# An interference stage with three products in every step, and sums of weights formed by accumulating transfers

### What is the reference?

```python
# r_x [1024, 2048]; e [1024, 4, 4] is gathered from four tables by ids
sr = enc(r_x, er_...); si = enc(r_x, ei_...)   # matmul, layer norm, gelu, matmul -> [B, 4, 512]
# attention of 8 heads over the 4 tokens, by magnitudes of complex scores -> attn_r, attn_i
R = einsum('bnd,ned->bne', attn_r, int_Wr) - einsum('bnd,ned->bne', attn_i, int_Wi)
I = einsum('bnd,ned->bne', attn_r, int_Wi) + einsum('bnd,ned->bne', attn_i, int_Wr)
phase = arctan2(Ii * Rj - Ri * Ij, Ri * Rj + Ii * Ij)
f = cos(phase) * strength[..., None]
sup_r = einsum('bijd,bjd->bd', f, R); sup_i = einsum('bijd,bjd->bd', f, I)   # then both over their norm
mr = sup_r @ Mr.T - sup_i @ Mi.T; mi = sup_r @ Mi.T + sup_i @ Mr.T
z = gelu(_ln(sqrt(mr**2 + mi**2) @ post_W.T + post_b))
h = relu(concat([z, r_x], 1) @ W_top1 + b_top1); h = relu(h @ W_top2 + b_top2); y = h @ W_top3
```

### Which lines change?

Steps 6 and 7 run by three products like the others; the copies of the imaginary part (`imaginary_late`) and ScalarE's copy of the result (`products_out`) go, and with them `interfere_by_four`. VectorE sums the weights only of steps 0 and 1. For steps 2 to 7 GpSimd issues a plain transfer of Wr into the place of the sum and, once that has landed, a second transfer that adds Wi to it; those of steps 6 and 7 use places that earlier steps free, and are issued between GpSimd's markings of zeros. One of the last splits of the projection's weights moves behind the third softmax on ScalarE and into the fourth on VectorE. The first quarter of the top layer's weights gets a place of its own and is loaded earlier, and the fillers are ordered by bank (`x_order`) and spread differently: 8, 6, 3, 1, 1, 2, 8 and 3 in place of 8, 5, 2, 2, 2, 10 and 3. The diff, cut:

```diff
...
                 sums_last = sb("w_sums_last", [P, 2, HALF], F32, same)
-                im_late = sb("im_and_minus_im", [P, 2, DT, DH], F32, same)
+                top_first = sb("top_first", [P, DT, D], F32, same)
             sup_t = sb("sup_t", [P, 3, DT, P], F32, late)
...
         x_home = sums_mid[:, 0:1, :]
-        top_homes = (a_sum, a_im)
+        top_homes = (top_first, a_im)
         def sum_of(s):
             if s < 2:
                 return (sup[:, :, :].rearrange("p j c -> p (j c)"), squares[:, :, :, :].rearrange("p h j c -> p (h j c)"))[s]
+            if s >= 6:
+                return (sums_mid[:, 1, :], sum_of(1))[s - 6]
             return sums_mid[:, s - 2, :] if s < 4 else sums_last[:, s - 4, :]
...
-                sp.wait_ge(S["products_done"], FOUR_FROM)
+                sp.wait_ge(S["products_done"], 2 * N if m else N)
                 sp.dma_start(top_homes[m].rearrange("p k c -> p (k c)"), w_plain[2 + m]).then_inc(top_loaded[m], 16)
...
             pool.dma_start(post_b[:, :], rows_in).then_inc(S["rows_loaded"], 16)
+            def begin_sum(s):
+                pool.dma_start(sum_of(s), w_plain[INT - TX + 2 + s][:, 0:HALF]).then_inc(sum_begun[s - 2], 16)
+
+            def add_to_sum(s):
+                pool.wait_ge(sum_begun[s - 2], 16)
+                pool.dma_start(sum_of(s), w_plain[INT - TX + 2 + s][:, HALF:UNIT], accum_op=ALU.add).then_inc(sum_added[s - 2], 16)
+
+            for s in range(2, 6):
+                begin_sum(s)
+            for s in range(2, 6):
+                add_to_sum(s)
             for s in range(2 * N):
+                if s == 2:
+                    pool.wait_ge(S["products_done"], 2)
+                    begin_sum(7)
+                if s == 3:
+                    add_to_sum(7)
+                if s == 4:
+                    pool.wait_ge(S["products_done"], N)
+                    begin_sum(6)
+                if s == 5:
+                    add_to_sum(6)
                 mark_zeros(s)
...
                     query_key_out(ft, idx)
-                    if idx % 2:
+                    if (ft, idx) in ((2, 1), (2, 3)):
...
             softmax_exp(2)
+            split_ahead(1)
             for t in range(4):
...
             for s in range(2 * N):
-                if s < FOUR_FROM:
-                    shared_out(s)
-                else:
-                    products_out(s)
+                shared_out(s)
                 phasor(s)
-                if s < 2:
-                    for mt in (2 * s, 2 * s + 1):
-                        imaginary_late(mt)
             lengths(0)
...
                 if s == SUP_AFTER:
+                    interfere(s)
+                if s == SUP_AFTER:
                     a = c.step(dve.tensor_tensor(products, *both(sin), ALU.mult))
-                    for part in range(2):
-                        terms(0, part)
+                    terms(0, 0)
                 if s is not None:
...
                 if s == SUP_AFTER:
+                    terms(0, 1)
                     for part in range(2):
                         add_pairs(0, part)
                     for part in range(2):
                         add_terms(0, part)
+                    interfere(s + 1)
                 if s is not None:
...
             extract(3, (2, 3))
-            softmax(3, lambda: o_low(2), lambda: o_low(3))
+            softmax(3, lambda: (o_low(2), split_lo(SPLIT - 1, (1,))), lambda: o_low(3))
             o_low(4)
...
             o_low(7)
-            sum_weights(2)
-            sum_weights(3)
             for mt in range(DT):
                 sum_parts(mt)
-            sum_weights(4)
-            sum_weights(5)
             for s in range(2 * N):
-                if s < FOUR_FROM:
+                if s < SUP_AFTER:
                     interfere(s)
...
+            x_order = [(at, mt) for mts in ((0, 1), (2, 3)) for at in range(4) for mt in mts]
+            x_order += [(at, mt) for at in range(4, 8) for mt in range(DT)]
+
             def top_x_turned(count):
                 x = x_home.rearrange("p k c -> p (k c)").rearrange("p (k b) -> p k b", k=KT // 2)
                 for _ in range(count):
-                    at, mt = divmod(next(x_product), DT)
+                    at, mt = x_order[next(x_product)]
                     m, i = divmod(at, 4)
                     if at == mt == 0:
                         pe.wait_ge(S["x_again_loaded"], 16)
-                        pe.wait_ge(S["ri_ready"], 2 * N)
+                    if at == 0 and mt % 2 == 0:
+                        pe.wait_ge(S["ri_ready"], 2 * N - 1 + mt // 2)
                     if i == mt == 0:
...
                             pe.wait_ge(S["a_ready"], DT)
-                        pe.wait_ge(S["sum_made"], s + 1)
+                        pe.wait_ge(*((S["sum_made"], s + 1) if s < 2 else (sum_added[s - 2], 16)))
                     for kt in range(DT):
...
             for s in range(2 * N):
-                if s < FOUR_FROM:
+                if s == SUP_AFTER:
+                    interfere(s, (2, 0))
+                    weigh(0, 3)
+                    interfere(s, (1,))
+                else:
                     interfere(s, (0, 1) if s < 2 else (2, 0, 1))
-                elif s == FOUR_FROM:
-                    interfere_by_four(s, ("re",))
-                    weigh(0, 3)
-                    interfere_by_four(s, ("im",))
-                else:
-                    interfere_by_four(s)
                 if s == N + 1:
                     weigh(0, 1)
                     weigh(0, 2)
+            top_x_turned(8)
             turn_sup(0, 0)
             turn_sup(0, 1)
-            top_x_turned(8)
+            top_x_turned(6)
             measure(0, 0)
             weigh(1, 1)
             weigh(1, 2)
             measure(0, 1, (0,))
-            top_x_turned(5)
+            top_x_turned(3)
             weigh(1, 3)
             measure(0, 1, (1,))
-            top_x_turned(2)
+            top_x_turned(1)
             turn_sup(1, 0)
-            top_x_turned(2)
+            top_x_turned(1)
             measure(1, 0, (0,))
...
                 pe.matmul(top_place(mt), x1[:, mt * P:(mt + 1) * P], ident[:, :], start=False, stop=False)
-            top_x_turned(10)
+            top_x_turned(8)
             pe.wait_ge(S["z2_ready"], 1)
...
```

More of the change, by code:

```diff
@@ L93 @@
 SUP_AFTER = 2 * N - 2
-FOUR_FROM = 2 * N - 2
 ROOT_AFTER, EXP_AFTER = (2, 1), (2, 2)
@@ L170, in build_program @@
         cols = sb("cols_sb", [P, 12, DT])
-        neg = sb("neg_bias", [P, 2, DT])
+        neg = sb("neg_bias", [P, DT])
         vecs = sb("vecs_sb", [P, 6, KT])
@@ L276, in build_program @@
             proj_done proj_free score_done score_free scored root_ready exp_in exp_ready rows_made blocks_ready
-            spread_done w_made o_made o_copied o_rest o_done a_ready as_ready im_late_ready dve
+            spread_done w_made o_made o_copied o_rest o_done a_ready as_ready dve
             roots_in sum_made shared_done shared_copied products_done ri_ready squared n2_ready y_ready y2_ready diag_made
@@ L284, in build_program @@
         top_loaded = [sem(f"top_loaded{i}") for i in range(2)]
+        sum_begun = [sem(f"sum_begun{s}") for s in range(2, 2 * N)]
+        sum_added = [sem(f"sum_added{s}") for s in range(2, 2 * N)]
         def loaded(u):
@@ L532, in query_key_out @@
                     put(k[:, 0, 0, :], high, high, cols[:, BK_I, :])
-                    put(k[:, 0, 1, :], low, high, neg[:, 0, :], -1.0)
-                    put(k[:, 1, 1, :], high, low, neg[:, 0, :], -1.0).then_inc(S["proj_free"], 1)
+                    put(k[:, 0, 1, :], low, high, neg[:, :], -1.0)
+                    put(k[:, 1, 1, :], high, low, neg[:, :], -1.0).then_inc(S["proj_free"], 1)
             def softmax_root(ft):
@@ L563, in diagonals @@
                                        scale=strength[:, i, j:j + 1]).then_inc(S["diag_made"], 1)
[L565 to L576, removed]
             def shared_out(s):
@@ L633, in _ @@
                 s_copy(1, n)
-            act.mul(neg[:, 0, :], cols[:, BK_I, :], -1.0).then_inc(S["neg_made"], 1)
-            act.mul(neg[:, 1, :], cols[:, BO_I, :], -1.0).then_inc(S["neg_made"], 1)
+            act.mul(neg[:, :], cols[:, BK_I, :], -1.0).then_inc(S["neg_made"], 1)
             ahead = [divmod(h, 2) for h in range(2 * V_I, 2 * SPLIT)]
@@ L645, in _ @@
                 s_words(1, n)
-            act.wait_ge(S["neg_made"], 2)
+            act.wait_ge(S["neg_made"], 1)
             query_key_out(0, 1)
@@ L1012, in _ @@
             spread_out(1)
-            split_lo(SPLIT - 1, (1,))
             extract(2)
@@ L1263, in interfere @@
                         mm.then_inc(S["products_done" if j == 1 else "shared_done"], 1)
[L1265 to L1281, removed]
             def weigh(half, n):
@@ L1286, in weigh @@
                     pe.wait_ge(S["diag_made"], N * N)
-                    pe.wait_ge(S["im_late_ready"], 2 * DT)
+                    pe.wait_ge(S["a_ready"], 2 * DT)
```

### Where does the old version spend its time?

How to read it: one execution, slowest core, us unless ns; L and a number is a source line. 1 busy time by engine, 2 the same in 40 slices (tenths; PEclk the granted TensorE clock), 3 DMA queues, 4 the chain that set the end, 5 groups by cost and what they waited for, 6 DMA issues and landing times.

```text
span 420.1 us, 5615 instructions; the slowest of 8 cores (415.7 to 420.1 us)
## 1 busy us (share of the span) xinstructions
PE 395.0 (94%) x2184; PEld 317.7 (76%) x2184; DVE 283.6 (68%) x442; ACT 283.4 (67%) x436; POOL 18.0 (4%) x24
## 2 busy tenths in 40 slices
PE   0788899799999999999999999999999999999997
PEld 0576667588777867777788888876678888889987
DVE  1478887897898698879575534534666569888521
ACT  3358766899979799688586996799565363223224
POOL 4400000000000000000000000000000012201000
PEclk9989999999999999999999999999999999999999
DMA  7999999999999999999999522222260067740000
GB/s 209 243 349 342 303 337 347 339 349 341 343 346 328 323 343 342 343 346 335 344 345 328 190 101 101 100 101 101 92 211 27 0 243 232 253 173 2 1 2 0
DMA packets 13876, 96.16 MB, mean 229 GB/s; under 512 B 1717, under 2 KB 1734, under 8 KB 2454
## 3 DMA queue, kind: packets, MB, share of 16 engines
q1 hardware_dynamic: 13546, 95.46, 67.1%
q0 software_dynamic: 304, 0.35, 0.4%
HBM read 95.80 MB, written 0.00 MB: 228 GB/s over the span
## 4 chain that ended last, share of the span: by engine, by line
PE 48%; DMA 26%; ACT 13%; DVE 10%; issue 3%; SPq 0%; ACTq 0%; DVEq 0%
DMA raw<-w1r 12%; PE high_banks L1261 7%; DMA raw<-w2r 7%; DVE w_lo L751 7%; PE low_banks L1145 7%; ACT w_hi L437 6%; PE low_banks L1131 5%; PE high_banks L1092 4%; DMA raw<-w1i 4%; PE low_banks L1092 4%; DMA raw<-w2i 3%; PE low_banks L1325 3%; PE high_banks L1237 3%; PE low_banks L1237 3%; ACT k_st L516 2%
## 5 line engine op out<-in xcount | busy, mean ns | idle before, releaser
L751 DVE TENSOR_TENSOR w_lo<-raw,w_hi 128x1024 fp32r<-128x1024 f32 x144 | 169.6, 1222 | 66.0 <-ACT w_hi L437 65.9
L437 ACT CAST w_hi<-raw 128x1024 fp32r<-128x1024 f32 x144 | 143.7, 1048 | 41.7 <-DMA raw<-w1r 23.3
L1092 PE MATMUL low_banks<-w_hi,x_hi 128*128 128x512 f32 x64 | 27.9, 436 | 17.6 <-DVE w_lo L751 17.6
L1092 PE MATMUL low_banks<-w_hi,hs 128*128 128x512 f32 x128 | 42.4, 400 | 0.8 <-DVE w_lo L751 0.8
L1092 PE MATMUL high_banks<-w_hi,hs 128*128 128x512 f32 x128 | 41.5, 396 | 0.4 <-DVE w_lo L751 0.4
L1145 PE MATMUL low_banks<-hs,w_hi 128*128 128x512 f32 x128 | 40.2, 395 | 0.0
L1092 PEld LDWEIGHTS low_banks<-w_hi,x_hi 128*128 128x128 f32 x64 | 13.0, 203 | 24.3 <-issue 13.1
L1092 PEld LDWEIGHTS low_banks<-w_hi,hs 128*128 128x128 f32 x128 | 24.0, 188 | 8.4 <-DVE w_lo L751 2.6
L1092 PEld LDWEIGHTS high_banks<-w_hi,hs 128*128 128x128 f32 x128 | 24.0, 188 | 6.8 <-issue 1.1
L1092 PE MATMUL high_banks<-w_hi,x_hi 128*128 128x512 f32 x64 | 26.0, 407 | 2.1 <-DVE w_lo L751 2.1
L1145 PEld LDWEIGHTS low_banks<-hs,w_hi 128*128 128x128 f32 x128 | 23.9, 188 | 5.3
(11 more groups left out here) (214 smaller groups left out, 667.7 us busy)
## 6 DMA issues: line engine op xcount, KB each, us to landing
raw<-w1r SPq DMA_DIRECT2D x16, 1024.0 KB, 17.0
raw<-w1i SPq DMA_DIRECT2D x16, 1024.0 KB, 14.4
raw<-w2r SPq DMA_DIRECT2D x16, 1024.0 KB, 14.3
raw<-w2i SPq DMA_DIRECT2D x16, 1024.0 KB, 14.2
raw<-w_plain SPq DMA_DIRECT2D x14, 1024.0 KB, 5.5
raw<-w_split SPq DMA_DIRECT2D x8, 1024.0 KB, 11.3
raw<-x SPq DMA_DIRECT2D x1, 1024.0 KB, 11.9
a_sum<-w_plain SPq DMA_DIRECT2D x1, 1024.0 KB, 6.3
```

The costliest lines, as they stand in the source:

```text
L437: act.copy(words(h)[0], unit_raw(u)[:, half * HALF:(half + 1) * HALF]).then_inc(S["w_hi_ready"], 1)
L751: dve.tensor_tensor(lo, unit_raw(u)[:, half * HALF:(half + 1) * HALF], hi, ALU.subtract)\
L1092: mm = pe.matmul(bank(4 * e + c), x[a_][:, k, :], w[b_][:, chunk * 512:(chunk + 1) * 512], start=k + j == 0, stop=k == KT - 1 and j == 2)
```

### How long did it take before?

| | before |
|---|---|
| median of 3 runs | 422.63 us |
| profiled execution | 421.98 us |
| its span, slowest core | 420.1 us |
| TensorE busy | 395.0 us (94%) |
| VectorE / ScalarE busy | 283.6 / 283.4 us |
| GpSimd busy | 18.0 us |
| bytes moved | 96.16 MB, 229 GB/s |
| granted TensorE clock, by core | 0.996 to 1.000 |
| VectorE sums of weights, each | 1.22 us |
| TensorE's wait for the spread weights of the third softmax | 0.5 us |

### What did the forecast say?

The prediction took TensorE's matmuls to set the pace from 309 us to 391 us. Its terms: 422.6 - 3.45 (products) - 0.5 (split) + 2.8 (wait) + 0.4 (latency) = 421.8 us, range 418.4 to 425.2 us.

### Did it help?

The kernel now needs 2.8% more time.

The changed kernel takes 434.34 us (median of 5 runs; the kernel before 422.63 us, 421.81 to 423.27). The ratio is 1.028, 95% interval 1.0265 to 1.0295: 2.8% slower. Now and then the cores of one die run at a lower clock and the run takes longer (one of the five here, 462.72 us; the other four took 433.67 to 434.54 us), and such runs are left out of every ratio.

A forecast was written before the change was run, and what follows sets the result against it.

The forecast's parts named there:

- Three products in steps 6 and 7 save 3.45 us, all on the chain: Steps 6 and 7: three products in place of four, each step 1.73 us shorter on TensorE, together 3.45 us.
- A split of weights moved away ahead of the stage gains 0.5 us: Before the third softmax: a 1.05 us ScalarE copy of weight halves leaves; only TensorE's 0.5 us wait behind it is gained.
- GpSimd issues the adding transfer behind the fifth marking of zeros, at about 359 us: Sum for step 6: its second transfer is issued only after GpSimd's fifth marking of zeros, which ended at 359.0 us before.
- It lands 4 to 5 us after its issue, so that TensorE waits 2.8 us: Start of step 6: the sum is complete at 363.5 to 364.5 us, so TensorE waits about 2.8 us.
- The slower end: Step 6: accumulating transfer lands 8 us or more after issue, TensorE waits 6 us or more, about 425.5 us; slower: 0.28.
- Latency in the last step, 0.4 us: Last step: VectorE's result in two operations, then the rest of step 6, adds about 2.5 us; fillers cover all but 0.4.
- Sums 2 to 5 are in time, and VectorE's sums bring nothing: Sums 2 to 5 start near 317 us, needed near 338 us; dropping four VectorE sums of 1.22 us off the chain saves nothing.

### Why was the prediction wrong?

The prediction was 421.8 us, no clear change, with a range of 418.4 to 425.2 us; measured were 434.3 us, 2.8% slower.

**The main cause.** TensorE waits 11.7 us at the start of step 6 for the accumulating transfer that completes the sum of weights (11.4 to 13.9 us on the eight cores), and its clock, granted at 0.50 after the idle time, makes the two products behind it take 6.5 us in place of 3.45 us. The transfers of GpSimd go out while SyncE's megabyte loads keep the 16 engines full (0.94 busy over 334 to 371 us, 0.68 before), and the second of a pair can't be issued until the first has landed. With the last two sums formed by VectorE, and GpSimd's transfers left only for sums 2 to 5, the kernel took 0.9928 (0.9904 to 0.9951) of the time before: the change less its four late transfers is about 3 us faster than before, with them 11.7 us slower.

**Three products in steps 6 and 7 save 3.45 us, all on the chain.** Half right: TensorE's work is shorter by 3.45 us, but only 2.1 us of it reach the end. From the start of step 6 to the end of the span it was 58.4 us before and, with the late sums by VectorE, 56.3 us (420.4 less 364.07, on another chip); in the changed kernel it was 56.3 us too, with the low clock's 3.1 us taken off. Where the rest went is told below, with the latency in the last step.

**A split of weights moved away ahead of the stage gains 0.5 us.** Right in direction: TensorE's wait of 0.5 us is gone, and on the slowest core step 6 was reached at 360.8 us in place of 361.7 us. What the rest of these 0.9 us comes from was not followed up; the cores reach step 6 over a stretch of 4 us and more in either kernel (355.3 to 360.8 us, before 357.2 to 361.7 us).

**GpSimd issues the adding transfer behind the fifth marking of zeros, at about 359 us.** Wrong: this step looked at GpSimd's program order and not at the wait for the first transfer inside it. That transfer took 8.5 us on the profiled core, 8.4 to 15.7 us on the eight, and the issue came at 358.2 to 365.1 us.

**It lands 4 to 5 us after its issue, so that TensorE waits 2.8 us.** The step that failed most. The estimate was read from transfers with less beside them (4.0 and 6.7 us for half a megabyte from SyncE, 3.0 us for a quarter from GpSimd). With a later load held back, so that the engines were empty around the issue, the adding half megabyte took 5.4 to 5.7 us; beside the loads it took 6.8 to 11.7 us. The 2.8 us of wait that this gave became 11.7 us. The trace shows two parts. On the profiled core the transfer was issued at 360.7 us, and no packet of GpSimd's queue moved until 365.3 us, while SyncE's queue alone kept the engines at 0.9 to 1.0. It was 4 to 5 us on six of the cores and 1.5 to 2 us on the two that issued last, as SyncE's loads ran out; with the engines empty it was 1.5 to 2 us as well. From then on both queues moved (0.52 and 0.44 of the engines over 366 to 367 us) until the loads were through. Whether the first part is a turn behind SyncE's loads or a later start of GpSimd's side stays open. The Trainium skill, DMA: Bandwidth & Descriptors, section "Queues, rings and completion order", says that each DMA engine goes round between its queues a packet at a time. The trace agrees as far as both queues share the engines in the second part, where the 1 MB loads stretch too (9.8 us in the median from 280 us on, 5.8 us before); a turn packet by packet it does not show, and in the first part GpSimd's queue had none.

**The slower end.** The prediction did name the right mechanism for a slower kernel, a transfer that crawls beside the megabyte loads. It priced it at 8 us from issue to landing, 6 us of wait and 425.5 us, left this end just outside its range of up to 425.2 us, and counted neither the late issue nor the clock.

**The bytes.** The prediction priced each transfer by its size and did not count the bytes against the room that was there: 2.1 MB of late transfers, and what was left of the 4.2 MB of early ones, go through engines that were at 0.68. Over the whole span the queue of GpSimd took about 4.5 us of all engines for each added MB (6.9% of 431.9 us less 0.4% of 420.1 us, over 6.29 MB), SyncE's loads 3.0 us (65.4% of 431.9 us over 95.46 MB). Adding is not what makes the awaited transfer late: with the second transfer of that pair made plain, TensorE still waited 10.5 to 12.2 us and the ratio was 1.0256 against 1.028. But 512 KB that are added keep the engines busy for 3.0 to 3.3 us, plain ones for 1.5 to 1.7 us, so the other five adding transfers may have their part in the crowd; no run tells how large it is.

**The time of issue.** That the sum would be in time if only its transfers left earlier was a theory that fell. Issued 15 us earlier, they left the kernel at 1.0247 (1.0208 to 1.0286): the first transfer of sum 7 then took up to 19.7 us, GpSimd stood in that wait ahead of its marking of zeros, and TensorE waited up to 12.0 us for the step that hung on it.

**The clock was left out.** The prediction put it at nothing and gave no reason. Granted was 1.00 (2.4 GHz) while TensorE was busy, and 0.50 (1.2 GHz) from within its wait until some us after matmuls had come back. With 26 matmuls that nobody reads in the wait it stayed at 1.00, the two products took 3.69 us and the ratio fell from 1.028 to 1.0226. The Trainium skill, TensorE: Matmul & The Clock Gate, Part 1, puts an idle TensorE at 1.2 GHz and a busy one at 2.4 GHz; the trace agrees, with 0.50 and 1.00.

**Latency in the last step, 0.4 us.** Too small: 1.4 us (56.3 us from the start of step 6 against 58.4 less 3.45). From the end of TensorE's products of step 7 to the last weighing of pairs it was 11.7 us before (378.1 to 389.8 us) and 13.3 us after (388.5 to 401.8 us). VectorE now forms the result of step 7 ahead of the rest of step 6 and runs without a gap from 383 to 401 us, so the chain goes through VectorE and no longer through the products of step 7. The kernel with the late sums on VectorE has the same stretch (372 to 390 us), and this is why it gains about 3 us and not the full sum.

**Sums 2 to 5 are in time, and VectorE's sums bring nothing.** Right within what the runs can tell: with all sums back on VectorE the ratio was 0.9938, with sums 2 to 5 by transfers 0.9928, and the intervals overlap.

### What carries over to other kernels?

A transfer that replaces a cheap operation is priced by the room in the DMA engines at the moment it runs, not by its size: read the share of the stretch, add the new bytes, and if the engines come near 1.0, take the landing times of that crowd. The eight early transfers filled the engines as well and cost nothing that could be measured, because nobody waited for what they held up. A chain of two dependent transfers pays that price twice, and an engine that must wait in its program for the first to land is late for all its other duties. A wait of TensorE long enough for its clock to fall costs more than itself: here 2.3 to 3.1 us on top of 11.7 us.

### What had not been expected of the hardware

Beside full queues the landing time of the same 512 KB transfer from GpSimd spread from 8.4 to 15.7 us over the eight cores of one execution, and to 19.7 us in the kernel with the earlier issue, while it was 5.4 to 5.7 us for an adding one in engines empty around its issue, and 5.1 to 5.4 us for a plain one where the other loads were running out. The Trainium skill, DMA: Bandwidth & Descriptors, section "Anatomy of one DMA", fits a transfer on GpSimd's path with 2.0 us and its bytes at 436 GB/s, an estimate of 3.2 us for 512 KB; here the fastest of this size on the changed kernel's profiled core took 4.7 us, and the measurement decides. While adding transfers alone were moved, full engines passed 190 to 207 GB/s; with the loads back they passed 315 to 344 GB/s a few us later. For the same 512 KB an adding transfer keeps the engines busy about twice as long as a plain one (3.0 to 3.3 us, 1.5 to 1.7 us), though it lands only some 0.4 us later.
